# Causal attention with both heads of a pair in each step, in 64x64 pieces of the array

## What was changed

A step now takes one key tile and both heads. Scores are four matmuls of 64 rows by 64 columns: the head picks the rows and the bank, the half of the key tile picks the columns. Q is no longer padded with zeros. The weighted sums and the sums of weights go into banks 4 and 5, for both heads at once, in eight 64x64 matmuls in two rounds: in the first the lower 64 keys go to the weighted sum and the upper 64 to the sum of weights, in the second the other way round, after a wait for the first. Steps are planned in twos: scores of i, first round of two older steps, scores of i + 1, second round, then units. ScalarE exps only the columns that the diagonal leaves and takes each logarithm and reciprocal over 128 partitions; DVE first copies the weighted sum out of its bank (`keep_out`) and later multiplies. There are six buffers of weights for four, and one bound serves both heads.

```diff
-LAG = 3
+LAG = 4
-    ORDER = [(0, 0), (1, 0), (0, 1), (1, 1), (2, 0), (2, 1), (3, 0), (3, 1)]
...
+    steps = [(p, c, kt) for p in range(NP) for c in range(NCH) for kt in range(4 * c + 4)]
+    def first_key(i):
+        p, c, kt = steps[i]
+        return max(0, 128 * (kt - 4 * c))
...
     def share(k):
-            act = 1005 - 422 * (r == n - 1) + 1040 * last
-            lost = sum(128 * max(0, 2 * r + j - 4 * c) for j in range(2))
-            free = 1.6 * act - 2 * (1024 - lost) / 2.4
+            act, cols = 0, 0
+            for v in (u, u + 1):
+                act += 0.255 + 0.835e-3 * 2 * (TC - first_key(v))
+                j = 40 + v - LAG
+                cols += TC - first_key(v) + 2 * (TC - first_key(j))
+                act += 1.2 * unit_end(j)
+            due += max(0.2, 1.06 * act - cols / 2400 - 0.2)
...
-    for i in range(NS + LAG + 3):
+    for i in range(0, NS + LAG, 2):
+        js = [j for j in (i - LAG, i - LAG + 1) if j >= 0]
+        ends = [j for j in js if unit_end(j)]
...
+            do("s", i)
+        for j in ends:
+            do("ln", j)
+        for j in js:
+            do("av_first", j)
+        if i < NS:
+            do("s", i + 1)
+        for j in js:
+            do("av_second", j)
+        for j in ends:
+            do("keep_out", j)
...
+        if i < NS:
+            pull(want)
...
             elif name == "s":
-                for j in range(2):
-                    kt = 2 * r + j
-                    lo = max(0, 128 * (kt - 4 * c))
-                    mm = e.matmul(ps[:, 2 * sl + j, lo:TC], KM[s][:, 128 * kt:128 * (kt + 1)],
-                                  QZ[s][:, h, TC * c + lo:TC * (c + 1)], start=True, stop=True)
+                for h in range(2):
+                    rows = slice(64 * h, 64 * h + 64)
+                    for half in (0, 64):
+                        mm = e.matmul(ps[half:half + 64, 2 * sl + h, lo:TC],
+                                      KM[s][rows, 128 * kt + half:128 * kt + half + 64],
+                                      QM[s][rows, TC * c + lo:TC * (c + 1)], start=True, stop=True)
...
-            elif name == "av":
-                for j in range(2):
-                    mm = e.matmul(ps[:, b, lo:TC], V[gr % 2][:, kt, pr, 64 * h:64 * h + 128], pt[:, i % 4, j, lo:TC],
+            elif name in ("av_first", "av_second"):
+                if second:
+                    w.wait_ge(*av_half.at(i + 1 - i % 2))
+                else:
+                    if kt == 0:
+                        bank(4)
+                        bank(5)
+                    if i >= 2:
+                        w.wait_ge(*av_mm.at(i - i % 2 - 1))
+                    w.wait_ge(*pt_made(i))
+                for half in (0, 64):
+                    rows = slice(half, half + 64)
+                    weighted = (half == 0) != second
+                    for h in range(2):
+                        if weighted:
+                            lhs = V[gr % 2][rows, kt, pr, 64 * h:64 * h + 64]
+                        else:
+                            lhs = blk2[rows, rows]
+                        mm = e.matmul(ps[64 * h:64 * h + 64, 4 if weighted else 5, lo:TC], lhs, pt[i % 6][rows, h, lo:TC],
...
+                e.activation(LR[c % 2][:, :], ps[:, 5, :], AF.Ln).then_inc(*den_ln.mark((p, c)))
...
+                e.tensor_copy(oacc[c % 2][:, :], ps[:, 4, :]).then_inc(*out_kept.mark((p, c)))
...
+                e.tensor_tensor(attn[:, c, p, :], oacc[c % 2][:, :], LR[c % 2][:, :],
+                                OP.mult).then_inc(*attn_dve.mark((p, c)))
...
-                e.memset(V[a[0]][:, :, :, 64:128], 1.0).then_inc(*ones_set.mark(a[0]))
-                    e.memset(QZ[s][64 - 64 * h:128 - 64 * h, h, :], 0.0).then_inc(*zeros_set.mark((s, h)))
```

More of the change, by code:

```diff
@@ L140, in build_nc @@
     ucol = small[:, 17:21]
-    nbias = small[:, 21:25]
+    nbias = small[:, 21:23]
     ps = nc.alloc_psum_tensor("ps", [128, 8, 512], F32)
@@ L158, in build_nc @@
     wst0 = at("wst0", [3, NM, 128], F32, R_V)
[L160 to L163, removed]
+    V = [at(f"V{i}", [16, 2, 128], BF16, R_V + 12 * KB * i) for i in range(2)]
+    QM = [at(f"QM{i}", [S], BF16, R_QK + 12 * KB * i) for i in range(2)]
+    KM = [at(f"KM{i}", [S], BF16, R_QK + 12 * KB * i + 4 * KB) for i in range(2)]
+    pt = [at(f"pt{i}", [2, TC], BF16, R_PT + 2 * KB * i if i < 4 else R_QK + 2 * KB * i) for i in range(6)]
+    oacc = [at(f"oacc{i}", [TC], F32, R_V + 20 * KB + 2 * KB * i) for i in range(2)]
     wqk = at("wqk", [2, NM, 128], BF16, R_W)
@@ L313, in build_nc @@
         put(2, 6 + 3 * j, "cast_v", 0, j)
-    put(2, 14, "v_ones", 0)
-    put(2, 20, "q_zeros", 1)
     def fill(s, n, units, each=2):
@@ L371, in build_nc @@
             do("norm", 0, 1 - i, 2, 7 - i)
-    do("q_zeros", 0)
-    do("v_ones", 1)
     for w in range(2):
@@ L385, in build_nc, with unit_end @@
     go(v14)
-    ORDER = [(0, 0), (1, 0), (0, 1), (1, 1), (2, 0), (2, 1), (3, 0), (3, 1)]
[L390 to L395, removed]
+    steps = [(p, c, kt) for p in range(NP) for c in range(NCH) for kt in range(4 * c + 4)]
     NS = len(steps)
     pair_end = {p: max(i for i in range(NS) if steps[i][0] == p) for p in range(NP)}
+    def first_key(i):
+        p, c, kt = steps[i]
+        return max(0, 128 * (kt - 4 * c))
+    def unit_end(i):
+        p, c, kt = steps[i]
+        return kt == 4 * c + 3
     def window(p):
@@ L466, in share @@
         due = 0
-        for u in range(40):
-            p, c, h, r, n, it = steps[u]
-            last = steps[u - 4][3] == steps[u - 4][4] - 1
-            act = 1005 - 422 * (r == n - 1) + 1040 * last
-            lost = sum(128 * max(0, 2 * r + j - 4 * c) for j in range(2))
-            free = 1.6 * act - 2 * (1024 - lost) / 2.4
-            due += free
+        for u in range(0, 40, 2):
+            act, cols = 0, 0
[5 more added lines that the diff above has]
+            due += max(0.2, 1.06 * act - cols / 2400 - 0.2)
             if u <= k:
                 part = due
-        return min(part / due * 40 / 39.5, 1)
+        return part / due
     hooks = dict(zip([(6, 10), (6, 12), (6, 14), (6, 20), (6, 22), (6, 24), (7, 0), (7, 1)],
@@ L490, in pull @@
             acc += 1
-    for i in range(NS + LAG + 3):
+    for i in range(0, NS + LAG, 2):
+        js = [j for j in (i - LAG, i - LAG + 1) if j >= 0]
+        ends = [j for j in js if unit_end(j)]
         if i < NS:
-            p, c, h, r, n, it = steps[i]
+            p = steps[i][0]
             k = i - 40 * p
@@ L499, in build_nc @@
                 win, acc = (window(p) if p < NP - 1 else window7()), 0
[L500 to L504, removed]
+            for u in (k, k + 1):
+                if (p, u) in hooks:
+                    do(*hooks[p, u])
             if p == 0:
-                want = 3 if k == 0 else max(10, (k - 2) * 108 / 37)
+                want = 6 if k == 0 else max(10, (k - 1) * 108 / 37)
             elif p < NP - 1:
@@ L509, in build_nc @@
             else:
-                want = 3 * k if k < 9 else 24 + (k - 8) * 6.6
+                want = 3 * k + 3 if k < 8 else 24 + (k - 7) * 6.6
+            do("s", i)
+        for j in ends:
+            do("ln", j)
+        if i == 0:
+            do("bound_out", 0, 5)
+        for j in js:
[6 more added lines that the diff above has]
+            do("keep_out", j)
         for step in later.pop(i, []):
             do(*step)
[L513 to L524, removed]
+        for j in ends:
+            later[i + 2] = [("invert", j), ("multiply", j)]
+        if i < NS:
             pull(want)
+    for i in sorted(later):
+        for step in later[i]:
+            do(*step)
     pull(10 ** 6)
@@ L578, in build_nc @@
         "bound_ln", "bound_root", "exped", "den_ln", "den_inv"))
+    av_half, out_kept = signal("av_half"), signal("out_kept")
     u1_cast, u1_ready, v1_cast, v2_cast, b2_half = (signal(n) for n in (
@@ L587, in build_nc @@
                             "v_dve", "attn_dve", "wo_dve", "x_first", "x_attn"))
-    eps_set, const_set, u2_cast, xb_pool, sq_pool, w_cast, ones_set, zeros_set, masked = (signal(n) for n in (
-        "eps_set", "const_set", "u2_cast", "xb_pool", "sq_pool", "w_cast", "ones_set", "zeros_set", "masked"))
+    eps_set, const_set, u2_cast, xb_pool, sq_pool, w_cast, masked = (signal(n) for n in (
+        "eps_set", "const_set", "u2_cast", "xb_pool", "sq_pool", "w_cast", "masked"))
     def xb_made(n, c, i):
@@ L616, in pt_made @@
     def pt_made(i):
-        return (masked if steps[i][3] >= steps[i][4] - 2 else exped).at(i)
+        p, c, kt = steps[i]
+        return (masked if kt >= 4 * c else exped).at(i)
     def sq_before(n, c):
@@ L861, in tensor @@
                 i = a[0]
-                p, c, h, r, n, it = steps[i]
-                s, sl = (p + 1) % 2, i % 2
+                p, c, kt = steps[i]
+                s, sl, lo = (p + 1) % 2, i % 2, first_key(i)
                 for which in range(2):
@@ L877, in tensor @@
```

(145 more changed lines are left out.)

## The program it belongs to

```python
x = x + 0.5 * ffn(layernorm(x))
x = x + attn(layernorm(x))
x = x + 0.5 * ffn(layernorm(x))

# attn: 16 heads of 64, S = 2048, D = 1024, causal
logits = jnp.einsum('bqhd,bkhd->bhqk', q, k) / math.sqrt(D_HEAD)
logits = jnp.where(causal, NEG_MASK, logits)
scores = jax.nn.softmax(logits, axis=-1)
attn = jnp.einsum('bhqk,bkhd->bqhd', scores, v)
return jnp.einsum('bqhd,hdm->bqm', attn, O_w) + O_b
# ffn: x @ U1 (1024x256) @ V1 (256x4096) -> gelu -> @ U2 (4096x256) @ V2 (256x1024)
```

## Baseline

| | |
|---|---|
| time, median of 3 runs | 838.05 us (837.37 to 838.32) |
| span of the profiled execution, slowest core | 834.4 us |
| cores in that execution | 832.6 to 834.4 us |
| PE busy | 797.6 us (96%), 4175 matmuls |
| ACT busy | 639.5 us (77%) |
| DVE busy | 408.3 us (49%) |
| POOL busy | 191.5 us (23%) |
| score matmuls, L875 | x640, 169.8 us busy |
| matmuls with V, L892 | x640, 169.6 us busy |
| exps, L1089 | x320, 318.7 us busy |

### One profiled run, no edit

The page is one execution under the profiler, slowest core; times in us unless marked ns, Lnnn a source line. Parts: engine busy times, 40 slices in busy tenths (PEclk is TensorE's granted clock), DMA queues, the critical chain, the costliest instruction groups (busy, mean ns, idle before and its releaser), DMA issues.

```text
span 834.4 us, 13715 instructions; the slowest of 8 cores (832.6 to 834.4 us)
## 1 busy us (share of the span) xinstructions
PE 797.6 (96%) x4175; PEld 383.2 (46%) x4175; DVE 408.3 (49%) x615; ACT 639.5 (77%) x820; POOL 191.5 (23%) x204
## 2 busy tenths in 40 slices
PE   7999999998899999999999999999899999999996
PEld 3334444443545445455454554644444444444442
DVE  3257687567554363543625546357333342335132
ACT  2766867477597999999999899998865657776763
POOL 0113170303312221322212322121114130032100
PEclk9999999999999999999999999999999999999999
DMA  8999200000303001120002110035300000202022
GB/s 257 307 326 302 98 1 1 1 2 0 114 1 103 0 2 24 41 76 28 2 8 57 58 45 1 1 127 190 114 1 1 1 26 1 76 26 76 26 102 101
DMA packets 17349, 56.81 MB, mean 68 GB/s; under 512 B 2048, under 2 KB 3456, under 8 KB 16768
## 3 DMA queue, kind: packets, MB, share of 16 engines
q1 hardware_dynamic: 17280, 55.94, 20.9%
HBM read 42.30 MB, written 13.63 MB: 67 GB/s over the span
## 4 chain that ended last, share of the span: by engine, by line
PE 80%; ACT 7%; issue 4%; DVE 4%; DMA 4%; POOL 0%; DVEq 0%; ACTq 0%; SPq 0%; POOLq 0%
PE ps L875 14%; PE ps L892 12%; PE ps L758 11%; PE ps L816 11%; PE ps L855 6%; PE ps L742 5%; PE ps L743 5%; PE ps L903 5%; ACT pt L1089 3%; DMA stg<-v 3%; PE ps L680 2%; PE ps L663 2%; PE ps L773 2%; PE ps L774 1%; ACT LR L1108 1%
## 5 line engine op out<-in xcount | busy, mean ns | idle before, releaser
L1089 ACT ACTIVATE pt<-ps,small 128x1024 bf16<-128x1024 f32 x320 | 318.7, 1025 | 56.0 <-PE ps L875 47.2
L995 ACT ACTIVATE hb<-ps,cols 128x512 bf16<-128x512 f32 x256 | 173.1, 686 | 75.0 <-PE ps L743 74.3
L875 PE MATMUL ps<-QZ,KM 128*128 128x512 bf16 (+3 forms) x640 | 169.8, 347 | 9.3 <-ACT pt L1089 7.5
L892 PE MATMUL ps<-pt,V 128*128 128x512 bf16 (+3 forms) x640 | 169.6, 347 | 1.3 <-POOL pt L1470 0.8
L1470 POOL TENSOR_TENSOR pt<-pt,cb 128x256 bf16<-128x256 bf16 x128 | 85.4, 679 | 328.7 <-ACT pt L1089 328.6
L816 PE MATMUL ps<-yb,wqk 128*128 128x512 bf16 x512 | 140.2, 379 | 2.7 <-DVE V L1350 1.2
L875 PEld LDWEIGHTS ps<-QZ,KM 128*128 128x128 bf16 x640 | 57.1, 97 | 77.3 <-issue 40.9
L892 PEld LDWEIGHTS ps<-pt,V 128*128 128x128 bf16 x640 | 60.1, 97 | 63.4 <-issue 4.2
L1359 DVE TENSOR_TENSOR attn<-ps,LR 64x512 bf16<-64x512 f32 x64 | 44.0, 688 | 70.9 <-ACT LR L1108 70.7
L758 PE MATMUL ps<-hb,u2b 128*128 128x512 bf16 x256 | 75.5, 379 | 1.9 <-ACT hb L995 1.6
L758 PE MATMUL ps<-hb,u2c 128*128 128x512 bf16 x256 | 75.4, 379 | 0.4 <-DVE qm L1180 0.2
(11 more groups left out here) (131 smaller groups left out, 873.0 us busy)
## 6 DMA issues: line engine op xcount, KB each, us to landing
x<-x SPq DMA_DIRECT2D x16, 512.0 KB, 13.2
out<-x SPq DMA_DIRECT2D x32, 256.0 KB, 2.0
stg<-u SPq DMA_DIRECT2D x10, 512.0 KB, 12.4
stg<-v SPq DMA_DIRECT2D x10, 512.0 KB, 12.2
wst<-wq SPq DMA_DIRECT2D x8, 512.0 KB, 4.7
wst<-wk SPq DMA_DIRECT2D x8, 512.0 KB, 4.1
wst<-wv SPq DMA_DIRECT2D x8, 512.0 KB, 8.0
wos<-wo SPq DMA_DIRECT2D x8, 512.0 KB, 4.2
```

Of the source, the lines that this page charges most:

```text
L875: mm = e.matmul(ps[:, 2 * sl + j, lo:TC], KM[s][:, 128 * kt:128 * (kt + 1)], QZ[s][:, h, TC * c + lo:TC * (c + 1)], start=True, stop=True)
L892: mm = e.matmul(ps[:, b, lo:TC], V[gr % 2][:, kt, pr, 64 * h:64 * h + 128], pt[:, i % 4, j, lo:TC], start=(kt == 0), stop=(kt == 4 * c + 3 ...
L995: e.activation(FFN[n][4][:, g % 4, :], ps[:, g % 3, :], AF.Gelu_apprx_tanh, bias=cols[:, C_B1 + fc:C_B1 + fc + 1]).then_inc(*gelu.mark((n, ...
L1089: e.activation(pt[:, i % 4, :, lo:TC], ps[:, 2 * (i % 2):2 * (i % 2) + 2, lo:TC], AF.Exp, bias=nbias[:, 2 * (p % 2) + h:2 * (p % 2) + h + ...
```

## Measured

The edit cost 1.3% of the run time.

The kernel got slower: 849.62 us (median; 848.01 and up) against 837.92 us, a ratio of 1.0134, with a 95% interval of 1.0114 to 1.0154. One of the four runs, at 869.55 us, had one pair of cores at a lower granted clock and is left out of the ratio. The profiled execution has a span of 848.1 us on its slowest core and 840.9 us on its fastest.

A forecast was written before the change was run, and what follows sets the result against it. It took TensorE as first bound, ScalarE right behind. Sum: 838 - 58 (scores) + 32 (shape changes) + 6 (second round's wait and others) - 2 (waits), about 816 us, range 797 to 835; faster 0.82.

The forecast's parts named there:

- Four 64x64 pieces run at once, row halves too, and scores take half, 58 us less: TensorE, scores of all eight pairs: about 117 us today, 58 us less if pieces in both row halves start together.
- The feared other side: TensorE: row halves take turns, scores cost the same, weighted sums double by 117 us; about 985 us; slower overall 0.14.
- Each change between narrow and whole-array matmuls costs about 0.1 us, 32 us in all: TensorE: 0.31 us between starts instead of 0.22; two changes each two steps, in 160 rounds, add 32 us.
- 6 us for the second round's wait, short diagonal pieces and the handed-over bank: TensorE: 6 us added for second round's wait for first, short diagonal pieces, single bank handed over at unit ends.
- ScalarE gives up 6.6 us a pair and lets the pace follow TensorE; 2 us of waits go too: ScalarE: a pair falls from 50.9 to about 44.3 us; pace follows TensorE, and about 2 us of waits go.
- GpSimd, said to be at about half before: Attention core before the change, 60 us stretch: DVE and GpSimd were said to be at about half.
- The granted clock stays at 1.00: Attention core: granted clock read as 1.00 in the 60 us stretch before; the sum has no term for it.

## Afterwards

### Why the prediction was wrong

The prediction was 816 us (797 to 835), faster with a chance of 0.82; measured were 849.6 us, 1.3% slower.

The main cause of the slower time is a wait that making the weighted sums in two rounds of 64x64 matmuls brings: the second round of weighted sums adds into the same addresses as the first, from the other half of the rows, and the kernel makes it wait for the first to end. From the start of the first round's last full matmul to the second round pass 0.55 us; the columns of that matmul and of the score step between cover only 0.43 us of it, or less on the diagonal. In 158 rounds that stands for 24.7 us in the trace. With each bank fed from one half of the rows only, so that no round waits for another (half of the products left out, the other half done twice, number, shapes and order of the matmuls as they were), the kernel took 826.1 us: 23.6 less, and 1.3% faster than before the change. That the two numbers nearly agree is partly luck. At whole clock a pair of heads took 51.6 us instead of 54.1, which is 20 us in eight pairs, since part of the gaps came back as waits elsewhere; the other 3 to 4 us were not traced.

Point by point:

- *Four 64x64 pieces run at once, row halves too, and scores take half, 58 us less.* Right. Four pieces start within 40 ns and four more follow 0.22 us later; the score columns went from 116 to 58 us. The feared other side, with row halves taking turns and some 985 us, did not come.
- *Each change between narrow and whole-array matmuls costs about 0.1 us, 32 us in all.* Right in size, but the sum met by luck: 280 changes and not 320, at 131 ns into wide (whole-array) and 96 ns into narrow (64x64) matmuls, 31.7 us in the trace. Another 3.6 us stand 27 ns at a time behind the first four narrow pieces, and with each bank fed from one half of the rows only a change into wide showed 106 ns. On the path it is worth less than it shows: 234 more changes added 28.5 us of such gaps and made a core 16.7 us slower, in a single run. The Trainium skill, TensorEngine Tiling (Array Packing), under Key Properties, says that "Changing tiling mode (not just tile) drains the TensorE"; the trace agrees in that a gap stands at each change, those 131 and 96 ns.
- *6 us for the second round's wait, short diagonal pieces and the handed-over bank.* This is the step that failed: the term of 6 us had no row behind it. The second round's wait alone, behind the short diagonal pieces too, was 24.7 us, and 4.5 us more stand ahead of first rounds in the 20 rounds with no wide matmul between. At the bank handed over no gap showed. The trace before had the number that was needed: a 512-column matmul lasts 0.38 us from start to end, though the next may start after 0.22. A successor that waits for its end can't be reckoned at the pace; it pays the full length and the way of the signal, about 0.17 us more here. The Trainium skill, PSUM — Partial Sum Buffer, under PSUM bank collisions raise a hardware error, quotes that "different row tiles are not able to access the same PSUM bank at the same time" and leaves it to software to order them; no run here tried it without that order, and the kernel without the wait kept each bank to one half of the rows.
- *ScalarE gives up 6.6 us a pair and lets the pace follow TensorE; 2 us of waits go too.* The first half is right: exps and logarithms cost what was reckoned (1113 ns for a full exp, 629 for a reciprocal), and ScalarE was busy 46.2 us of 60 instead of 55.3. (GpSimd, said to be at about half before, was busy 16.0 us of 60; nothing hung on it.) But the scores' waits for exps, by the view of waits, grew from 7.5 to 11.6 us. An engine with much idle time still holds the scores up where two score steps follow closely: with both between the rounds the kernel took 858.7 us, with 22 us standing between the two.
- *The granted clock stays at 1.00.* Assumed and not priced. After the change it fell to 1.2 GHz for 3.4 or 6.8 us at the head of the last pair on five of eight cores, at a pause of 2.42 us on TensorE that all eight had. Cores of the changed kernel at a mean clock of 0.999 took 840.6 and 841.0 us, those at 0.992 took 846.4 to 848.1. Before the change cores at 0.999 and above took 833.2 us on average, 7.6 less; so of the 11.7 us by which the kernel got slower some 4 are the clock's, as the slowest core counts. The Trainium skill, TensorE: Matmul & The Clock Gate, Part 1, says that the clock goes by how busy the engine has been lately. The trace agrees in that the five falls came in the pause or less than 2 us behind it, but three cores had the same pause and kept 1.00 there.

With the gaps at their measured size the same sum gives 838 - 58 + 32 + 25 + 8 - 2 = 843 us, and with the falls of the clock about 847. That it comes near 849.6 is no proof of each term: it counts every gap in full, which the experiments don't bear out, and it keeps 2 us of saved waits that did not come.

### What to carry to other kernels

Reckon a chain within TensorE, where one matmul waits for another's end, by the full length of a matmul and the signal, not by the pace: here 0.55 us from start to start, of which the matmul's own columns and one step of other work hid 0.22 each. When several row halves are packed into one array, plan the banks so that each is written from one half, or put independent work between: with two full score steps there, 0.43 us, the gap ahead of the second rounds went from 24.7 to 3.8 us, though the second score step then waited for an exp. Small standing gaps that come in every step can spend the whole gain in array use: count them, times their number, before the gain.

### What the runs showed that I had not expected

- With the projections made of 64x64 pieces too, the clock fell far more often: with them on 64 of 128 rows the mean granted clock was 0.951 to 0.973 and the kernel took 860.8 us, though its pace at whole clock was 51.7 us a pair against 54.1. Whether it is the empty rows or the pauses that bring the falls more often was not separated.
- The wait and the changes of shape gave 2.5 and 2.4 us a pair when each went alone, but 3.9 us when both went, and 28.5 us of added gaps cost 16.7 us. Gaps on the busiest engine stand partly in place of waits for another, even where that other one is idle a quarter of the time.
- A change into narrow pieces costs twice: 96 ns ahead of the first four, and 27 ns more ahead of the next four, whether scores or weighted sums. With no wide matmul just before, the same step from scores to weighted sums showed 2 ns (20 rounds of the kernel without the waits).
- Where the second round crosses over to the other bank, the last four pieces of a round start within 35 ns, and the change into a wide matmul shows 131 ns behind the first of them. In the kernel that keeps each bank to one half of the rows they start within 10 ns, and the change shows 106 ns. Why is open.
